# Attention on one Trainium2 core: the query maxima in four parts per image, 32 pairs ahead of the scores, with one half-slot of scores per part

## The chip, the cores and the metric

One core of one Trainium2 chip runs the whole program. The metric is device time in microseconds (us) of one execution. The engines that matter are TensorE (PE, matmuls into PSUM), VectorE (DVE), ScalarE (ACT), GpSimd (POOL) and SyncE (SP), whose queue issues the DMAs. Each engine executes its own instructions in order and waits on semaphores.

## What is computed

The program is a convolution block, an attention block and a small mixture of experts on x of shape (16, 32, 56, 56). The change is in the attention alone. Cut to that:

```python
# t: tokens of an image, 3136 x 32, after the convolution block; Ln over channels
q, k, v = x @ Wq + bq, x @ Wk + bk, x @ Wv + bv
scores = einsum('bqd,bkd->bqk', q, k) / sqrt(32)      # 16 images, 3136 x 3136
attn = softmax(scores, axis=-1)
out = einsum('bqk,bkd->bqd', attn, v)                 # then residuals and experts
```

## The kernel before

`build_program` runs three blocks, one after the other: `prepare` (convolution, norms, the fp16 stacks of keys and queries in DRAM), `attend` and `finish` (division by the softmax sum, experts). Only `attend` is changed.

`attend` goes through N = 16 images. The 3136 tokens are NC = 25 chunks of 128, of which the last is a half chunk of 64; NF = 24 are full. Queries are also cut in NT = 7 tiles of 448 columns. For a stable softmax each query's maximum over all keys is needed before its exponentials. So all scores are computed twice:

- **Maxima** (`maxima`, L908 on PE and L1018 on DVE). A unit is one chunk of 128 queries against one tile of 448 keys: one matmul into one of the three PSUM banks of `psX` and one DVE reduction (L1027) to one column of `XM` (or `XE`, half chunk). Two units are a pair; its two matmuls use the two halves of the array's rows (`US` on partitions 0 to 63, `UH` on 64 to 127) and run side by side. An image has 172 units, XPAIRS = 86 pairs. A pair waits until DVE has freed its banks (`x_done`, at least the first reduction of the pair before it).
- **Turn** (`turn_max` L929, `max_parts` L1029, `max_halves` L1036), once per image: DVE takes the maximum over the 7 tiles of all 24 chunks (L1032) and of the half chunk (L1034), PE transposes the result (L933), DVE copies it (L1039), joins the halves (L1041) and splits it in two fp16 terms (L1045, L1047). SP then writes them with four DMAs (`max_rows`, L867 and L868) as extra rows into the query stack `US`, so that the score matmul subtracts the maximum by itself.
- **Scores** (`scores`, L890). A slot is two matmuls of 128 keys by 448 queries in one of the two slot buffers of `psS`, and one exponential of 896 columns on ACT (L995) into the ring `PR` of 6. Slot number `at` waits until the exponential of slot `at - 2` is done (`p_ready`, L895). The half chunk of keys of a whole image is two slots (L899, four banks), with exponentials L990 into `PL`.
- **Sums** (`sums`, L935). Two slots of four key chunks are a quad. Four groups of 32 columns of the array work side by side into `psV` (L941, fp32). After the 6th quad of a tile the half chunk is added with 64-row weights (L947), and ACT copies `psV` to `O` (`keep`, L1002).

The order is written out by hand. Before the first scores stand the 86 pairs of image 0 and 12 pairs of image 1. Then 16 x 43 steps follow. A step s on PE is: two slots of scores, one pair, the sums of the step before (not in step 0 of an image), one pair. The two half-chunk slots of the next image are the slots of step 42. The pairs run 98 ahead (one image and AHEAD = 6 steps), so the last 49 steps have none. The turn of image n + 1 stands behind the first pair of step 37 of image n. SP's queue runs `max_rows(n + 1)`, `store(n)`, `load(n + 3)` per image. POOL has no work in `attend`.

Of the kernel before, what the change touches and what calls it, by code (L numbers as in the profile page):

```python
# [16 lines left out]
P = 128  # L17
# [765 lines left out]
def attend(nc, scr):  # L783
# [3 lines left out]
    with ExitStack() as ctx:  # L787
# [6 lines left out]
        def sem(name):  # L794
# [12 lines left out]
        LOADS = 6  # L807
        KS, US, UH = sb("KS", [P, B, T], F16), sb("US", [P, B, T], F16), sb("UH", [P, B, T], F16)
        V = sb("V", [P, B, NC, C])
        O = sb("O", [P, B, T])  # L810
        PR = sb("PR", [P, PRS, 2, TILE])
        PL = sb("PL", [P, 2, 4, TILE])
        XM = sb("XM", [P, NT, NF])
        XE = sb("XE", [P, 4])
        negm = sb("negm", [P, NC])
        mt = sb("mt", [NC, P])
        mrow = sb("mrow", [NC, 2, P], F16)
# [6 lines left out]
        names = "c_in s_full p_ready p_used v_full x_full x_done negm_ready mrow_ready m_in o_ready order"  # L824
        (c_in, s_full, p_ready, p_used, v_full, x_full, x_done, negm_ready, mrow_ready, m_in, o_ready,
         order) = map(sem, names.split())
# [4 lines left out]
        def first_place(m):  # L831
            return 0 if m == 0 else 2 * XPAIRS + (m - 1) * (2 * XPAIRS + 1)

        def place(m, pair):
            return first_place(m) + 2 * pair + (m >= 1 and pair >= 1)

        def turn_place(m):
            return first_place(m + 1) + (2 if m + 1 < N else 0)


# [3 lines left out]
        def pairs_of(n, s):  # L844
            m, first = (n + 1, 2 * (s + AHEAD)) if s + AHEAD < STEPS else (n + 2, 2 * (s + AHEAD - STEPS))
            return [(m, first), (m, first + 1)] if m < N else []

        def turns(n, s):
            return s + AHEAD == STEPS and n + 1 < N

        @block.sync
        def _(sp):
            def load(n):
                b = n % B
                val = scr["val"][n]
                for dst, src in ((KS[:, b], scr["ks"][n]), (US[:, b], scr["us"][n]),
                                 (UH[HALF:P, b], scr["us"][n, 0:HALF]),
                                 (V[:, b, 0:NF].rearrange("p k c -> p (k c)"), val[:, 0:NF * C]),
                                 (V[0:HALF, b, NF], val[0:HALF, NF * C:NC * C]),
                                 (V[HALF:P, b, NF], val[0:HALF, NF * C:NC * C])):  # L860
                    sp.dma_start(dst, src).then_inc(k_in[b], 16)

            def max_rows(n):
                sp.wait_ge(mrow_ready, n + 1)
                for h in range(2):
                    row = US[C * (2 * h + 1):C * (2 * h + 1) + 1, n % B]
                    sp.dma_start(row[:, 0:TF].rearrange("a (k c) -> a k c", k=NF), mrow[1:NC, h]).then_inc(m_in, 16)  # L867
                    sp.dma_start(row[:, TF:T], mrow[0:1, h, 0:HALF]).then_inc(m_in, 16)  # L868
# [8 lines left out]
            max_rows(0)  # L877
            for n in range(N):
                if n + 1 < N:
                    max_rows(n + 1)  # L880
                store(n)
                if n + B < N:
                    sp.wait_ge(v_full, (n + 1) * NT)
                    load(n + B)
# [4 lines left out]
        def _(pe):  # L889
            def scores(n, i):  # L890
                b, at = n % B, n * SU + i
                if i == 0:
                    pe.wait_ge(m_in, 64 * (n + 1))
                if at >= 2:
                    pe.wait_ge(p_ready, at - 1)  # L895
                for j in range(2):
                    if i < 2:
                        for h, t in enumerate(half_tiles(2 * i + j)):
                            last = nc.tensor.matmul(psS[HALF * h:HALF * h + HALF, i, j, 0:TILE], KS[:, b, TF:T],  # L899
                                                    US[:, b, t * TILE:(t + 1) * TILE], start=True, stop=True)  # L900
                    else:
                        t, c = divmod(i - 2, NF // 2)
                        c = 2 * c + j
                        last = nc.tensor.matmul(psS[:, i % 2, j, 0:TILE], KS[:, b, c * P:(c + 1) * P],  # L904
                                                US[:, b, t * TILE:(t + 1) * TILE], start=True, stop=True)
                last.then_inc(s_full, 1)

            def maxima(m, pair):  # L908
                b, at = m % B, place(m, pair)
                if pair == 0:  # L910
# [3 lines left out]
                for j in range(2):  # L914
                    u = (US, UH)[j][HALF * j:HALF * j + HALF, b]
                    k = KS[HALF * j:HALF * j + HALF, b]
                    o = psX[:, (at + j) % 3, 0:TILE]
                    if pair < 2:
                        for h, t in enumerate(half_tiles(2 * pair + j)):
                            last = nc.tensor.matmul(o[HALF * h:HALF * h + HALF], u[:, TF:T], k[:, t * TILE:(t + 1) * TILE],  # L920
                                                    start=True, stop=True)
                    else:
                        t, c = divmod(pair - 2, NF // 2)
                        c = 2 * c + j
                        last = nc.tensor.matmul(o, u[:, c * P:(c + 1) * P], k[:, t * TILE:(t + 1) * TILE],  # L925
                                                start=True, stop=True)
                    last.then_inc(x_full, 1)

            def turn_max(m):  # L929
                at = turn_place(m)  # L930
                pe.wait_ge(x_done, at - 2)
                pe.wait_ge(negm_ready, 2 * m + 2)
                nc.tensor.transpose(psX[0:NC, at % 3, 0:P], negm[:], ident[:]).then_inc(x_full, 1)  # L933

            def sums(n, q4):  # L935
                b, (t, k) = n % B, divmod(q4, QUADS)
                pe.wait_ge(p_ready, n * SU + 2 * q4 + 4)
                if k == 0 and n * NT + t >= 1:
                    pe.wait_ge(o_ready, n * NT + t)
                for q in range(G):  # L940
                    last = nc.tensor.matmul(psV[C * q:C * q + C, 0:TILE], V[:, b, G * k + q, :],  # L941
                                            PR[:, (2 * q4 + q // 2) % PRS, q % 2, :], start=(k == 0), stop=(k == QUADS - 1))
                last.then_inc(p_used, 1)
                if k == QUADS - 1:
                    a, w = HALF * (t % 2), TILE // G
# [6 lines left out]
            def ahead(n, s):  # L952
                pairs = pairs_of(n, s)
                if pairs:
                    maxima(*pairs[0])
                if turns(n, s):
                    turn_max(n + 1)

            def behind(n, s):
                pairs = pairs_of(n, s)  # L960
                if pairs:
                    maxima(*pairs[1])

            pe.wait_ge(c_in, 16)
            for pair in range(XPAIRS):
                maxima(0, pair)
            for s in range(STEPS - AHEAD, STEPS):
                ahead(-1, s)
                behind(-1, s)
            scores(0, 0)  # L970
            scores(0, 1)
            for n in range(N):
                for s in range(STEPS):
                    for i in (2 * s + 2, 2 * s + 3):
                        if i < SU:
                            scores(n, i)
                        elif n + 1 < N:
                            scores(n + 1, i - SU)
                    ahead(n, s)
                    if s >= 1:  # L980
                        sums(n, s - 1)
# [552 lines left out]
```

## Time and profile before

| what | us |
|---|---|
| median of 3 runs | 3082.78 (3080.33 to 3083.63) |
| profiled execution, own time | 3085.89 |
| its span | 3084.1 |
| first maxima matmul of `attend` | at 774.49 |
| first score matmul | at 899.58 |
| last pair of maxima on DVE, no more from here | 2453.2 |
| end of the last `keep` | 2548.12 |

Times inside the span are counted from its start. `attend`'s own work is thus 125.09 us of maxima alone, 1553.62 us of steps with maxima, 94.92 us of steps without. "Idle before" in brackets in a timeline row is time in which that engine had nothing to do, and what ended it. PEld is the load of weights, which overlaps matmuls. Rows of equal instructions in a run are merged (x4 are four), and the duration shown of a matmul holds its way through the array, so the start of the next group, not a row's own duration, tells how long PE was held.

### The profile page before, as it was taken

What the parts mean: (1) busy time and instruction counts of PE and PEld (TensorE: products, weight loads), DVE (VectorE), ACT (ScalarE), POOL (GpSimd) and SP (SyncE); (2) the same over time, 40 slices, a digit from 0 to 9 for tenths busy, and PEclk for the clock granted to TensorE, in tenths of its full rate; (3) what the DMA queues carried; (4) which work ended last, traced back from release to release, by engine and by line L of the source; (5) the groups of instructions that cost most, each with busy time, mean ns of one, the idle gap of its engine ahead of it and who ended that gap; (6) DMA issues with size and microseconds to landing.
All of it is one profiled execution on the core that took longest, in us unless ns stands there. A gap on an engine that the chain in (4) does not pass through costs nothing. (4 is left out here: it accounts for less than half of the span.)

```text
span 3084.1 us, 48223 instructions
## 1 busy us (share of the span) xinstructions
PE 2487.4 (81%) x18582; PEld 995.0 (32%) x18582; DVE 2402.0 (78%) x4213; ACT 1653.8 (54%) x2170; POOL 273.4 (9%) x260
## 2 busy tenths in 40 slices
PE   1846467483469999999999999999999994877786
PEld 0423132231012222222222222222222224766664
DVE  4455546455899999999999999999999803888887
ACT  0233243334027777777777777777777791333332
POOL 0000000000000000000000000000000000545455
PEclk9978778785569999999999999999999995666666
DMA  5585765813200111011101110110110003122220
GB/s 129 116 197 151 178 160 155 209 70 152 69 1 1 53 53 54 1 53 54 53 2 54 53 36 18 53 53 14 40 53 22 4 19 131 64 71 88 70 87 21
DMA packets 55030, 220.95 MB, mean 72 GB/s; under 512 B 13478, under 2 KB 26402, under 8 KB 46114
## 3 DMA queue, kind: packets, MB, share of 16 engines
q1 hardware_dynamic: 53354, 214.13, 23.9%
q10 hardware_dynamic: 1464, 3.95, 0.4%
q8 instruction: 137, 2.24, 0.3%
q14 instruction: 75, 0.61, 0.1%
HBM read 81.67 MB, written 74.60 MB: 51 GB/s over the span
## 5 line engine op out<-in xcount | busy, mean ns | idle before, releaser
L1027 DVE TENSOR_REDUCE at_XM<-at_psX 128x1 f32<-128x448 f32 x2688 | 1552.4, 620 | 66.6 <-PE at_psX L925 39.4
L995 ACT ACTIVATE at_PR<-at_psS 128x896 f32<-128x896 f32 x1344 | 1159.5, 914 | 368.2 <-PE at_psS L904 365.9
L941 PE MATMUL at_psV<-at_PR,at_V 128*32 128x448 f32 x5376 | 644.4, 551 | 0.5 <-ACT at_PR L995 0.5
L904 PE MATMUL at_psS<-at_US,at_KS 128*128 128x448 f16 x2688 | 629.8, 355 | 2.5 <-ACT at_PR L995 0.9
L925 PE MATMUL at_psX<-at_KS,at_US 64*128 64x448 f16 x1344 | 501.2, 373 | 83.3 <-DVE at_XM L1027 76.6
L925 PE MATMUL at_psX<-at_KS,at_UH 64*128 64x448 f16 x1344 | 501.3, 373 | 0.0
L925 PEld LDWEIGHTS at_psX<-at_KS,at_US 64*128 64x128 f16 x1344 | 125.1, 93 | 750.2 <-DVE at_XM L1027 718.2
L904 PEld LDWEIGHTS at_psS<-at_US,at_KS 128*128 128x128 f16 x2688 | 205.0, 98 | 287.9 <-ACT at_PR L995 140.8
L1327 POOL TENSOR_TENSOR fi_WE<-fi_WE 128x256 f32<-128x256 f32 (+1 forms) x224 | 213.0, 980 | 172.5 <-DVE fi_WE L1381 171.6
L1333 POOL TENSOR_TENSOR fi_T<-fi_T,fi_RES 128x800 f32<-128x800 f32 x16 | 30.0, 1875 | 1918.1 <-DVE fi_T L1396 1918.1
L326 PE MATMUL psA<-sb_stacks,sb_lhs 128*32 128x448 f32 x1568 | 174.2, 574 | 23.5 <-DMA sb_stacks<-sb_T 10.5
L1200 PE MATMUL fi_psO<-fi_wv,fi_SUMS 128*128 128x33 f32 x800 | 143.3, 352 | 36.9 <-DVE fi_wz L1485 31.9
L1381 DVE TENSOR_TENSOR fi_WE<-fi_psE,fi_WT 128x512 f32<-128x512 f32 (+1 forms) x208 | 133.0, 666 | 43.9 <-PE fi_psE L1227 33.9
L1227 PE MATMUL fi_psE<-fi_wz,fi_ZS 128*128 128x256 f16 x400 | 104.5, 380 | 74.2 <-DVE fi_WE L1381 73.9
L1200 PEld LDWEIGHTS fi_psO<-fi_wv,fi_SUMS 128*128 128x128 f32 x800 | 142.6, 279 | 41.0 <-DVE fi_wz L1485 32.2
L941 PEld LDWEIGHTS at_psV<-at_PR,at_V 128*32 128x32 f32 x5376 | 105.8, 108 | 142.1 <-issue 136.0
L285 PE MATMUL psA<-sb_stacks,sb_lhs 128*32 128x448 f32 x448 | 51.0, 617 | 117.8 <-DMA sb_stacks<-sb_Xp 117.8
L925 PEld LDWEIGHTS at_psX<-at_KS,at_UH 64*128 64x128 f16 x1344 | 125.0, 93 | 0.0
L298 PE MATMUL psT<-sb_ident,sb_stacks 128*124 128x128 f32 x448 | 67.1, 292 | 66.1 <-ACT sb_TT L435 66.1
L1298 ACT ACTIVATE fi_SQ<-fi_XH 128x800 f32<-128x800 f32 x16 | 13.9, 870 | 188.4 <-DVE fi_XH L1416 188.4
L990 ACT ACTIVATE at_PL<-at_psS 128x896 f32<-128x896 f32 x32 | 27.6, 914 | 144.8 <-PE at_psS L899 144.8
L679 DVE SCALAR_TENSOR_TENSOR sb_X<-sb_T,sb_w7e,sb_X 128x3136 f32<-128x3136 f32 x20 | 69.8, 3491 | 39.3 <-ACT sb_T L424 38.1
(185 smaller groups left out, 2060.6 us busy)
## 6 DMA issues: line engine op xcount, KB each, us to landing
sb_stacks<-sb_Xp SPq DMA_DIRECT2D x64, 496.8 KB, 12.3
sb_stacks<-sb_T SPq DMA_DIRECT2D x64, 443.0 KB, 8.1
sums<-at_O SPq DMA_DIRECT2D x16, 1568.0 KB, 6.2
fi_SUMS<-sums SPq DMA_DIRECT2D x16, 1568.0 KB, 6.6
at_KS<-key_stacks SPq DMA_DIRECT2D x16, 784.0 KB, 7.8
at_US<-query_stacks SPq DMA_DIRECT2D x16, 784.0 KB, 9.6
key_stacks<-sb_KS SPq DMA_DIRECT2D x13, 784.0 KB, 3.9
query_stacks<-sb_YU SPq DMA_DIRECT2D x13, 784.0 KB, 3.6
```

What stands on the lines that cost most here:

```text
L298: last = nc.tensor.transpose(psT[0:GR, u % 2, q * P:(q + 1) * P], XS[:, n, a:a + GR], ident[:])
L326: last = nc.tensor.matmul(o, w, v, start=(j == 0), stop=(j == 6))
L679: last = nc.vector.scalar_tensor_tensor(out=x3, in0=yrows(T2[:], YTOP, i, H), scalar=w7e[:, i:i + 1], in1=x3, op0=ALU.mult, op1=ALU.add)
L904: last = nc.tensor.matmul(psS[:, i % 2, j, 0:TILE], KS[:, b, c * P:(c + 1) * P], US[:, b, t * TILE:(t + 1) * TILE], start=True, stop=True)
L925: last = nc.tensor.matmul(o, u[:, c * P:(c + 1) * P], k[:, t * TILE:(t + 1) * TILE], start=True, stop=True)
L941: last = nc.tensor.matmul(psV[C * q:C * q + C, 0:TILE], V[:, b, G * k + q, :], PR[:, (2 * q4 + q // 2) % PRS, q % 2, :], start=(k == 0), s ...
L995: nc.scalar.activation(PR[:, (i - 2) % PRS], psS[:, i % 2, :, 0:TILE], ACT.Exp).then_inc(p_ready, 1)
L1027: nc.vector.tensor_reduce(o, psX[:, (at + j) % 3, 0:TILE], AX.X, ALU.max).then_inc(x_done, 1)
L1200: last = nc.tensor.matmul(psO[:, h, q * (C + 1):(q + 1) * (C + 1)], SUMS[:, b, a:a + P], wv[:], start=True, stop=True)
L1227: last = nc.tensor.matmul(psE[:, u % 2, j * EC:(j + 1) * EC], ZS[:, b, a:a + P], wz16[:, 0:EC], start=True, stop=True)
L1327: return nc.gpsimd.tensor_tensor(WE[:, s, 0:h, 0:w], WE[:, s, 0:h, 0:w], WE[:, s, h:2 * h, 0:w], ALU.add)
L1381: nc.vector.tensor_tensor(WE[:, u // 2, :, q:q + j].rearrange("p e k c -> p k e c"), psE[:, u % 2, 0:j * EC].rearrange("p (k e c) -> p k e ...
```

## The change

Only `attend` differs.

- **Steps.** 42 per image (was 43): S0, first pair, sums of two steps before (LAG = 2, across images), further pairs, S1, where S0 and S1 are the two slots of the step. At steps 0, 12, 24, 36 a half-slot stands ahead of S0 (`half_scores`): two matmuls of 64 keys by 448 queries in one bank, one exponential of 448 columns. It takes a number in the same ring of two, and waits for `m_in`. The ring `PR` has 8 places.
- **Maxima.** Units of an image are ordered in four parts: 7 chunks x 7 tiles three times (49 units each), then 3 chunks x 7 and the 4 units of the half chunk (25). LEAD = 32 pairs stand ahead of the first scores. 86 pairs over 42 steps are two per step, and three in steps 20 and 41.
- **Turns.** Four per image, each behind the pair that follows the part's last one: `max_parts`, transpose, copy (`max_turned`). The split in fp16 terms moves from DVE to POOL (`rows`), and SP writes two DMAs per part (four for the last).
- **Half chunk.** `V` gets one more chunk, so that it lies with zeros in the other 64 rows; the last matmuls of a tile are of 128 rows (were 64). A memset at the start stands ahead of SP's first loads.
- **SP's queue**: `store(n - 1)` and `load(n + 2)` stand behind the second `max_rows` of image n.

```diff
-        STEPS = NT * QUADS + 1
-        SU = 2 * STEPS
-        XPAIRS = 2 * STEPS
-        AHEAD = 6
-        PRS = 6
+        STEPS = NT * QUADS
+        PARTS = 4
+        PC = 2 * TILE // P
+        PSTEPS = 2 * QUADS
+        SLOTS = 2 * STEPS + PARTS
+        UNITS = NF * NT + PARTS
+        XPAIRS = UNITS // 2
+        LEAD = 32
+        LAG = 2
+        PRS = 8
...
+        def pairs_of(n, s):
+            q = n * STEPS + s
+            a, z = (min(LEAD + k * XPAIRS // STEPS, N * XPAIRS) for k in (q, q + 1))
+            return [divmod(g, XPAIRS) for g in range(a, z)]
...
+        def slot(n, s, j):
+            return n * SLOTS + 2 * s + s // PSTEPS + 1 + j
+        def half_slot(n, p):
+            return n * SLOTS + p * (2 * PSTEPS + 1)
...
+            sp.wait_ge(zeroed, 1)
             for n in range(B):
                 load(n)
...
+            def half_scores(n, p):
+                b, at = n % B, half_slot(n, p)
+                pe.wait_ge(m_in, rows_in(n, p))
                 if at >= 2:
                     pe.wait_ge(p_ready, at - 1)
+                for h, t in enumerate(half_tiles(p)):
+                    last = nc.tensor.matmul(psS[HALF * h:HALF * h + HALF, at % 2, 0, 0:TILE], KS[:, b, TF:T],
+                                            US[:, b, t * TILE:(t + 1) * TILE], start=True, stop=True)
                 last.then_inc(s_full, 1)
...
+            def scores(n, s, i):
+                b, at, (t, c) = n % B, slot(n, s, i), divmod(2 * s + i, NF // 2)
+                if at >= 2:
+                    pe.wait_ge(p_ready, at - 1)
...
-            def turn_max(m):
-                at = turn_place(m)
+            def turn_max(m, p):
+                at = turn_place(m, p)
                 pe.wait_ge(x_done, at - 2)
-                pe.wait_ge(negm_ready, 2 * m + 2)
+                pe.wait_ge(negm_ready, turned_parts(m, p))
...
-                        last = nc.tensor.matmul(psV[C * q:C * q + C, q * w:(q + 1) * w], V[a:a + HALF, b, NF, :],
-                                                PL[a:a + HALF, n % 2, t // 2, q * w:(q + 1) * w], start=False, stop=True,
+                        last = nc.tensor.matmul(psV[C * q:C * q + C, q * w:(q + 1) * w], V[:, b, NF + t % 2, :],
+                                                PL[:, t // 2, q * w:(q + 1) * w], start=False, stop=True,
...
                 for s in range(STEPS):
+                    pairs = pairs_of(n, s)
+                    if s % PSTEPS == 0:
+                        half_scores(n, s // PSTEPS)
+                    scores(n, s, 0)
+                    if len(pairs) >= 1:
+                        maxima(*pairs[0])
+                    q = n * STEPS + s - LAG
+                    if q >= 0:
+                        sums(*divmod(q, STEPS))
+                    for pair in pairs[1:]:
+                        maxima(*pair)
+                    scores(n, s, 1)
...
+        @block.gpsimd
+        def _(pool):
+            def rows(m, p):
...
+                nc.gpsimd.tensor_copy(mrow[0:h, a, 0], mt[0:h, a]).then_inc(order, 1)
+                pool.wait_ge(order, k + 1)
+                nc.gpsimd.tensor_tensor(mrow[0:h, a, 1], mt[0:h, a], mrow[0:h, a, 0], ALU.subtract).then_inc(mrow_ready, 1)
```

On PE, before, the half chunk of keys of an image (L899: eight half-size matmuls, four banks) stands where a step's two slots stand (L904); L925 is a pair of maxima, L941 the sums:

```order
L904 MATMUL at_psS<-at_US,at_KS 128x448 x4
L925 MATMUL at_psX<-at_KS,at_US 128x448
L925 MATMUL at_psX<-at_KS,at_UH 128x448
L941 MATMUL at_psV<-at_PR,at_V 32x448 x4
L925 MATMUL at_psX<-at_KS,at_US 128x448
L925 MATMUL at_psX<-at_KS,at_UH 128x448
L899 MATMUL at_psS<-at_US,at_KS 64x448 x8
```

On PE now, around step 12 of image 0 (L961 scores, L952 the half-slot, L981 maxima, L999 sums):

```order
L999 MATMUL at_psV<-at_PR,at_V 32x448 x4
L981 MATMUL at_psX<-at_KS,at_US 128x448
L981 MATMUL at_psX<-at_KS,at_UH 128x448
L961 MATMUL at_psS<-at_US,at_KS 128x448 x2
L952 MATMUL at_psS<-at_US,at_KS 64x448 x2
L961 MATMUL at_psS<-at_US,at_KS 128x448 x2
L981 MATMUL at_psX<-at_KS,at_US 128x448
```

The half-slot now stands between S1 of one step and S0 of the next, four times per image, so three slots follow one another where two did.

On DVE, before, one turn of an image (L1027 the reductions):

```order
L1027 TENSOR_REDUCE at_XM<-at_psX 128x1 x168
L1032 TENSOR_REDUCE at_negm<-at_XM 128x24
L1034 TENSOR_REDUCE at_negm<-at_XE 128x1
L1027 TENSOR_REDUCE at_XE<-at_psX 128x1 x2
L1039 COPY at_mt<-at_psX 25x128
L1041 TENSOR_TENSOR at_mt<-at_mt 1x64
L1045 CAST at_mrow<-at_mt 25x128
L1047 TENSOR_TENSOR at_mrow<-at_mt,at_mrow 25x128
```

On DVE now, the last two of the four turns of an image (L1094 the reductions):

```order
L1094 TENSOR_REDUCE at_XM<-at_psX 128x1 x48
L1105 TENSOR_REDUCE at_negm<-at_XM 128x7
L1094 TENSOR_REDUCE at_XM<-at_psX 128x1 x2
L1113 COPY at_mt<-at_psX 7x128
L1094 TENSOR_REDUCE at_XM<-at_psX 128x1 x18
L1094 TENSOR_REDUCE at_XE<-at_psX 128x1 x4
L1104 TENSOR_REDUCE at_negm<-at_XE 128x1
L1105 TENSOR_REDUCE at_negm<-at_XM 128x3
L1094 TENSOR_REDUCE at_XM<-at_psX 128x1 x2
L1113 COPY at_mt<-at_psX 4x128
L1116 TENSOR_TENSOR at_mt<-at_mt 1x64
```

A turn is shorter, and there are four of them. On PE, step 20 of image 0, one with three pairs, ends with two pairs side by side and a turn (L991):

```order
L999 MATMUL at_psV<-at_PR,at_V 32x448 x4
L981 MATMUL at_psX<-at_KS,at_US 128x448
L981 MATMUL at_psX<-at_KS,at_UH 128x448
L981 MATMUL at_psX<-at_KS,at_US 128x448
L981 MATMUL at_psX<-at_KS,at_UH 128x448
L991 MATMUL at_psX<-at_ident,at_negm 7x128
L961 MATMUL at_psS<-at_US,at_KS 128x448 x4
```

Before, two pairs without scores or sums between them stood once per image, in step 0.

## Rows read from the trace of the kernel before

**Rows 1.** The page: busy time, granted clock in 40 slices, the exponentials' group (mean ns)
```profile
PE 2487.4 (81%) x18582; PEld 995.0 (32%) x18582; DVE 2402.0 (78%) x4213; ACT 1653.8 (54%) x2170; POOL 273.4 (9%) x260
...
PEclk9978778785569999999999999999999995666666
...
L995 ACT ACTIVATE at_PR<-at_psS 128x896 f32<-128x896 f32 x1344 | 1159.5, 914 | 368.2 <-PE at_psS L904 365.9
```

**Rows 2.** Windows: maxima alone, steps with maxima, one image, steps without
```profile
core 0: us, PE busy (x) PEld busy (x) DVE busy (x) ACT busy (x) POOL busy (x), PEclk, DMA share, GB/s
774.49:899.58 125.09, 54.79 (x205) 10.47 (x205) 113.45 (x200) 0.00 (x0) 0.00 (x0) 0.50 0.12 35
899.58:2453.20 1553.62, 1527.53 (x11076) 438.25 (x11074) 1494.38 (x2641) 1160.99 (x1384) 0.00 (x0) 1.00 0.11 36
1515.00:1619.43 104.43, 102.64 (x750) 29.45 (x753) 100.61 (x179) 78.01 (x94) 0.00 (x0) 1.00 0.12 40
2453.20:2548.12 94.92, 90.46 (x643) 20.39 (x641) 2.19 (x8) 86.28 (x104) 0.00 (x0) 1.00 0.05 18
```

**Rows 3.** Timeline, steps 42 and 0: start, duration, engine, line, [idle before]
```profile
1525.95 0.95 PE L899 MATMUL at_psS<-at_US,at_KS 128*64 128x448 f16 x8
...
1527.13 0.96 PE L941 MATMUL at_psV<-at_PR,at_V 128*32 128x448 f32 x8
...
1528.02 0.40 PE L947 MATMUL at_psV<-at_PL,at_V 64*32 64x112 f32 x8
...
1528.34 0.36 PE L925 MATMUL at_psX<-at_KS,at_US 64*128 64x448 f16 x1
...
1528.64 0.93 PE L904 MATMUL at_psS<-at_US,at_KS 128*128 128x448 f16 x4
...
1529.23 1.73 ACT L995 ACTIVATE at_PR<-at_psS 128x896 f32<-128x896 f32 x2 [0.21 <-PE at_psS L904]
...
1529.50 0.36 PE L925 MATMUL at_psX<-at_KS,at_US 64*128 64x448 f16 x1
...
1530.58 0.36 PE L925 MATMUL at_psX<-at_KS,at_US 64*128 64x448 f16 x1 [0.72 <-DVE at_XM L1027]
```

**Rows 4.** Timeline, the turn of one image
```profile
1513.64 0.38 PE L920 MATMUL at_psX<-at_KS,at_US 64*64 64x448 f16 x2
...
1514.06 0.48 DVE L1032 TENSOR_REDUCE at_negm<-at_XM 128x24 f32<-128x168 f32 x1
1514.45 0.15 DVE L1034 TENSOR_REDUCE at_negm<-at_XE 128x1 f32<-128x4 f32 x1
1514.63 1.16 DVE L1027 TENSOR_REDUCE at_XE<-at_psX 128x1 f32<-128x448 f32 x2
...
1514.75 0.27 PE L933 MATMUL at_psX<-at_ident,at_negm 128*25 128x128 f32 x1 [0.72 <-DVE at_negm L1034]
...
1515.71 0.27 DVE L1039 COPY at_mt<-at_psX 25x128 f32<-25x128 f32 x1
...
1515.85 0.38 PE L920 MATMUL at_psX<-at_KS,at_US 64*64 64x448 f16 x2
...
1517.45 0.36 PE L925 MATMUL at_psX<-at_KS,at_US 64*128 64x448 f16 x1 [0.36 <-DVE at_XE L1027]
```

**Rows 5.** Timeline, steps without maxima
```profile
2491.91 1.17 PE L904 MATMUL at_psS<-at_US,at_KS 128*128 128x448 f16 x4
2492.53 0.11 PEld L904 LDWEIGHTS at_psS<-at_US,at_KS 128*128 128x128 f16 x2 [0.50 <-ACT at_PR L995]
```

**Rows 6.** Groups of instructions on POOL, shapes apart
```profile
L1333 POOL TENSOR_TENSOR fi_T<-fi_T,fi_RES 128x800 f32<-128x800 f32 x16 | 30.0, 1875 | 1918.1 <-DVE fi_T L1396 1918.1
...
L1327 POOL TENSOR_TENSOR fi_WE<-fi_WE 128x128 f32<-128x128 f32 x16 | 9.1, 571 | 0.0
```

**Rows 7.** One line (SP, L867): ns min, median, max of an issue
```profile
L867 SPq DMA_DIRECT2D at_US<-at_mrow x32: 758/766/867, 887.1 to 2457.6; - x32
```

**Rows 8.** The page's DMA issues: size each, us to landing
```profile
out<-fi_OUT SPq DMA_DIRECT2D x64, 96.0 KB, 1.8
```

More of the change, by code:

```diff
@@ L827, in attend, with chunks_of @@
         o_out = [sem(f"o_out{b}") for b in range(B)]
         block = ctx.enter_context(nc.Block())
[L831 to L838, printed above, removed]
+        LC = NF - (PARTS - 1) * PC
+        def chunks_of(p):
+            return PC if p < PARTS - 1 else LC + 1
@@ new lines, in unit, with last_pair, place, turn_place @@
+        def unit(u):
+            p = min(u // (PC * NT), PARTS - 1)
+            t, j = divmod(u - p * PC * NT, PC if p < PARTS - 1 else LC)
+            return (PC * p + j, t) if t < NT else (NF, u - NF * NT)
+        def last_pair(p):
+            return ((p + 1) * PC * NT - 1) // 2 if p < PARTS - 1 else XPAIRS - 1
+        def place(m, i):
+            return (m * (UNITS + PARTS) + 2 * i + sum(last_pair(p) + 1 < i for p in range(PARTS - 1))
+                    - (m >= 1 and i == 0))
+        def turn_place(m, p):
+            if p < PARTS - 1:
+                return place(m, last_pair(p) + 1) + 2
+            return place(m + 1, 0) + 2 if m + 1 < N else place(m, XPAIRS - 1) + 2
@@ L848, in turns, with rows_in @@
-        def turns(n, s):
-            return s + AHEAD == STEPS and n + 1 < N
+        def rows_in(n, p):
+            return 16 * (n * ROWS + (2 * (p + 1) if p < PARTS - 1 else ROWS))
         @block.sync
@@ L874, in _ @@
             sp.dma_start(ident[:], scr["ident"]).then_inc(c_in, 16)
+            sp.wait_ge(zeroed, 1)
             for n in range(B):
                 load(n)
-            max_rows(0)
             for n in range(N):
[L879 to L884, printed above, removed]
+                for p in range(PARTS):
+                    max_rows(n, p)
+                    if p == 1 and n >= 1:
+                        store(n - 1)
+                        if n - 1 + B < N:
+                            sp.wait_ge(v_full, n * NT)
+                            load(n - 1 + B)
+            store(N - 1)
             for b in range(B):
@@ L970, in _ @@
-            scores(0, 0)
-            scores(0, 1)
+            pe.wait_ge(c_in, 16)
+            for m, i in first_pairs():
+                maxima(m, i)
             for n in range(N):
                 for s in range(STEPS):
[L974 to L981, printed above, removed]
-                    behind(n, s)
+                    pairs = pairs_of(n, s)
[10 more added lines that the diff above has]
+                    scores(n, s, 1)
@@ L997, in keep, with exponentials @@
+            def exponentials(n, s, i):
+                at, f = slot(n, s, i), n * 2 * STEPS + 2 * s + i
+                act.wait_ge(s_full, at + 1)
+                if f >= PRS:
+                    act.wait_ge(p_used, (f - PRS) // 2 + 1)
+                nc.scalar.activation(PR[:, f % PRS], psS[:, at % 2, :, 0:TILE], ACT.Exp).then_inc(p_ready, 1)
             def keep(n, t):
@@ L1049, in step @@
-            def step(n, s):
-                pairs = pairs_of(n, s)
-                if turns(n, s):
-                    max_parts(n + 1)
-                    dve.wait_ge(negm_ready, 2 * n + 4)
-                if pairs:
-                    maxima(*pairs[0])
-                if turns(n, s):
-                    max_halves(n + 1)
-                if pairs:
-                    maxima(*pairs[1])
-            for pair in range(XPAIRS):
-                maxima(0, pair)
-            for s in range(STEPS - AHEAD, STEPS):
-                step(-1, s)
+                    o = XE[:, t:t + 1] if c == NF else XM[:, t, c:c + 1]
@@ L1065, in _ @@
+            nc.vector.memset(V[HALF:P, :, NF], 0.0)
+            nc.vector.memset(V[0:HALF, :, NC], 0.0).then_inc(zeroed, 1)
+            for m, i in first_pairs():
+                maxima(m, i)
             for n in range(N):
                 for s in range(STEPS):
-                    step(n, s)
+                    for m, i in pairs_of(n, s):
+                        maxima(m, i)
 def finish(nc, wts, scr, out):
```

204 lines of the change are left out of this document (105 added, 99 removed).

## The prediction

> **What bounds the kernel now.** Read the windows first [rows 2]. `attend` has three stretches. In the first, 125.09 us with maxima alone, PE works at the lower clock (0.50, so 1.2 GHz) and is busy 54.79 us; DVE is busy 113.45. 98 pairs and one turn: some 1.27 us a pair. In the last, 94.92 us for 49 steps without maxima, ACT and PE share the pace. Between lie 1553.62 us at the full clock, with both PE and DVE near the top (1527.53 and 1494.38), and there the question is which of the two holds the other.
>
> The timeline answers it [rows 3]. From start to start, sums take 0.89 (1527.13 to 1528.02), the half chunk's sums 0.32, a pair 0.30 (1528.34 to 1528.64), two slots of scores 0.86 (1528.64 to 1529.50). One step is 0.86 + 0.30 + 0.89 + 0.30 = 2.35, without a gap for anybody. DVE could do two reductions in 1.08 (the two that start at 1514.63 give way to the copy at 1515.71) [rows 4], 2.16 per step. So PE sets the pace, and whatever holds PE adds to the time in full; DVE's reserve of 0.19 per step buys nothing. The image checks this: 104.43 [rows 2], less 7 x 0.32 for L947 and 1.5 for the turn (below), is 100.7, over 43 steps 2.34. I use 2.34.
>
> **The change, part by part.** Everything is summed against the profiled execution, span 3084.1, own time 3085.89; the difference then goes onto the median of 3082.78.
>
> *Stretch one: 98 pairs become 32.* 32 x 1.27 = 40.6, one smaller turn at the lower clock 0.8, and the memset ahead of the first loads, which no row prices: between 0 and 0.5, taken 0.2 (two small DVE instructions). 41.6 against 125.1: **-83.5**. It hides nothing else, since nothing else ran there.
>
> *Stretch three.* Steps without maxima: 1376 pairs, less 32, at 86 per 42 steps are gone after 656.4 of 672 steps, so 15.6 are left instead of 49. Before, 94.9 over 49 steps is 1.94; the fixed part is the last turn and the last sums and copy, some 4 us, leaving 1.86 a step. 15.6 x 1.86 + 4 + 0.6 for one half-slot = 33.6: **-61.3**.
>
> *Stretch two, the plain steps.* 656.4 instead of 639 steps of 2.34: +40.7. The order inside (S0, pair, sums, pair, S1) is the same ring S S P V P as before, cut at another place; S1 and the next S0 stand side by side as two slots did. Sums two steps back and 8 places in `PR` only loosen a wait that PE did not have. The first two steps have no sums: -1.8 (2 x 0.89); before, step 0 of 15 images had none but had two pairs side by side, which cancel (-0.89 + 0.78).
>
> *Pairs side by side.* The second must wait for DVE's first reduction: 1529.50 to 1530.58 is 1.08, not 0.30 [rows 3]. 1344 pairs in the loop, 1313 of them in twos, leave 31 third pairs: 31 x 1.08 = **+33.5**.
>
> *The half-slots.* This is the large term. S1, half-slot, S0 follow one another in a ring of two, with nothing between S1 and S0 but the two small matmuls of the half-slot. S0 waits until S1's exponential is done (`p_ready`). From a slot's start to its exponential's 0.59 (1528.64 to 1529.23) [rows 3], the exponential 0.91 [rows 1], the way back to PE 0.06, as from DVE in the turn (1514.63 + 1.16 = 1515.79, PE at 1515.85) [rows 4]: 1.56 from S1 to S0. Without a half-slot S0 comes after 0.39 (half of 0.86, less the change of shape). So each costs 1.17, and the matmuls of the half-slot disappear in it. That PE does wait in this way is in the steps without maxima: a slot's weights at 2492.53 come 0.62 after the slot before, 0.50 of it idle until ACT [rows 5]. 64 of them, 63 in this stretch: +73.7. Taken off: step 43 with its half block of 0.88 (1525.95 to 1526.83, which is 1527.13 less a pair) [rows 3], already gone with the count of steps. The lowest price would be two matmuls and two changes of shape, 0.4; the highest 1.56.
>
> *The turns.* Before: pair at 1513.64, transpose at 1514.75 (1.11, not 0.30), pair at 1515.85 (1.10, with 0.90 of sums in it), pair at 1517.45 (1.60, not 1.16, for DVE had four small instructions on its hands) [rows 4]: 0.81 + 0.20 + 0.44 = 1.45. A turn now has one reduction of 49 elements, between 0.15 (4 elements) and 0.48 (168): 0.24. The transpose then comes 0.8 after its pair, excess 0.5, and 0.2 for itself; DVE's copy (0.27) ends before the next pair's data is there, so the 0.44 goes. 0.72 for the first two parts, 0.83 in step 20, where the turn follows side by side pairs, 0.85 for the last with its two reductions: 0.78 on average (0.65 to 0.95). 63 x 0.78 = 49.1 against 14 x 1.45 = 20.3: **+28.8**. DVE's copies and reductions, some 0.7 per turn, lie beside PE's work.
>
> *Half chunk's sums.* 109 x against 104 x 0.32. L947's weights were 64 rows high, now they are 128 like those of the sums before them. Between matmuls of one shape the rows show no gap (four of scores in 0.86, 0.19 each and 0.10 at the end), and 0.10 at each change of shape. The sums' end before L947 has this 0.10 too, so it should go: 109 x 0.23 = 25.1 against 104 x 0.32 = 33.3, **-8.2**; +1.6 if the gap has another cause. I take the -8.2, because every such gap in rows 3 stands at a change of shape and none elsewhere. The Trainium skill (TensorEngine Tiling (Array Packing), section Key Properties) says that a change of tiling mode, not just of the tile, drains TensorE. By that rule the sum is the one taken; without it, it would be 10 higher; no row before shows a tile's last sums without the change.
>
> *The rows' way to `US`.* New on POOL: two instructions per part of at most 7 x 128. Not in this trace; nearest are 0.57 (128x128) and, far above, 1.88 (128x800) [rows 6]; below zero is excluded, since POOL had no work here. From the transpose: DVE's copy ends at +1.23 (1515.98 against 1514.75) [rows 4], POOL 0.1 + 0.57 + 0.1 + 0.57, SP two issues of 0.77 [rows 7], the second landing 1.8 after its start [rows 8]: 5.2 us. PE reaches the half-slot 7.5 us after the transpose (the rest of step 39 after it, 0.2 + 0.89 + 0.30 + 0.39, two steps and one third pair; for the second and third part three steps and 0.6). So no wait, with 2.3 to spare; at POOL's upper price the way takes 7.8 and 48 half-slots wait 0.3: +14. The Trainium skill (GPSIMD Engine Reference, section Key points) says POOL's SBUF interfaces contend with DVE instructions that read two SBUF inputs; DVE has one such here (the join of the halves), and no run yet shows both at once.
>
> DVE loses 0.5 us of fp16 work per image, which was beside PE already except for the 0.44 counted above. `store` and `load` behind the second `max_rows` have 50 steps until their data is needed, and `o_ready` has then long come: nothing. `keep` falls between the exponentials of a step, where ACT has 0.6 to spare: nothing.
>
> **Sum.** -83.5 - 61.3 + 40.7 - 1.8 + 33.5 + 73.7 + 28.8 - 8.2 = +21.9, and the start-up of the loop is alike. With the uncounted half pair and roundings I take +23: span 3107, own time 3109, **median 3106**.
>
> **The rivals.**
> *DVE holds the pace, not PE.* Then PE has room to catch up and the half-slots are hidden. For it: 100.61 busy of 104.43 [rows 2]. Against: after the turn's hold PE falls back at once to its step, never a shorter one, and reductions side by side take 0.54. It would give: no half-slot term (-74), no L947 (-25): 3007, clearly faster. It decides where DVE's step exceeds 2.34. Chance 0.07.
> *Half of the hold is made good*, because pairs or turns fall together with it and wait only once: -23 from the half-slots and turns: 3083, no change. The places (steps 0, 12, 24 against turns at 9 steps after) lie apart, against it. Chance 0.06.
> *The rows come late.* POOL or the small DMAs take over 7.5 us from the transpose; each us beyond it costs 48 us (48 half-slots). At 8 us 3130, at 9 us 3178. For it: nobody has timed POOL on these shapes; against: 2.3 us of room. Chance 0.08.
> *The clock falls* in the new holds: PE went from 0.50 to 1.00 with the first scores and kept 1.00 through the turn's holds of 0.7 us and the steps without maxima [rows 1, 2]; the new holds are 0.9. A step at 1.2 GHz is nearer 4.2 us than 2.34, so one such step per half-slot would be +118, 3220. Chance 0.01.
> The forecast itself: 0.78.
>
> **How the numbers follow.** The forecast's own spread: turns -8 to +11, half-slots -8 to +8, L947 up to +10, stretch one and three 3 either way: 3092 to 3122. The two cases below it hold 0.13, the two above 0.09. 3086 to 3128 takes in the forecast's spread whole and the nearer ends of the cases beside it, and leaves out less than two tenths. About 0.2% (6 us) can be told from no change. Faster 0.08, same 0.07, slower 0.85.
>
> **What would show it.** First scores near 816, not 899.6. Steps of 2.34 between half-slots. At each half-slot PE idle 0.7 to 0.9 until ACT, S0 1.56 after S1. Pairs side by side 1.08 twice an image. An image of 42 steps takes 104.43 - 2.34 (a step fewer) + 2 x 1.08 (third pairs) + 4 x 1.17 + 1.7 (turns) - 0.6 (L947), near 110. `m_in` waited for nowhere. The last maxima near 2536, the end of `attend` near 2571. Wrong, if images take 105 or less, or if half-slots wait for a DMA.

## The result

Median 3101.66 us (3098.76 to 3103.46) after the change, 3082.83 (3080.33 to 3083.63) before: ratio 1.0062, 95% interval 1.0044 to 1.0079. The change makes the kernel slower, by 18.8 us. The prediction gave 3106, and +23. One run of the kernel before, on the chip of e9 and e10, was in a slow state (3993.99 us at a mean clock of 0.55) and stands in no figure here; all its other runs lie between 3076.6 and 3087.0.

The profiled execution spans 3101.5 us, 17.4 more than before. The windows of the changed kernel, in the order of [rows 2]: maxima alone, steps with maxima, one image, steps without maxima (length; busy us and instructions of each engine; granted clock). As in [rows 2], the steps with maxima end where DVE starts its last reduction.

```profile
core 0: us, PE busy (x) PEld busy (x) DVE busy (x) ACT busy (x) POOL busy (x), PEclk, DMA share, GB/s
775.40:815.87 40.47, 18.06 (x66) 3.43 (x67) 36.15 (x64) 0.00 (x0) 0.70 (x2) 0.50 0.35 103
815.87:2531.07 1715.20, 1616.49 (x11672) 472.46 (x11670) 1576.52 (x2843) 1225.89 (x1485) 43.42 (x124) 1.00 0.10 34
1506.65:1616.15 109.50, 103.25 (x749) 30.23 (x748) 100.86 (x183) 78.46 (x95) 2.80 (x8) 1.00 0.11 38
2531.07:2566.09 35.02, 32.06 (x233) 7.59 (x233) 1.41 (x6) 29.09 (x36) 0.70 (x2) 1.00 0.01 1
```

The start shrank from 125.09 to 40.47, the end from 94.92 to 35.02, and the steps between grew from 1553.62 to 1715.20. An image takes 109.50 instead of 104.43, though it has one step fewer. PE's busy time in it hardly moved (103.25 against 102.64): 5.1 us longer, 0.6 of it work, the rest PE standing still. The groups of the page say on whom it stands (busy us, mean ns; idle before, releaser):

```profile
L1094 DVE TENSOR_REDUCE at_XM<-at_psX 128x1 f32<-128x448 f32 x2688 | 1550.9, 619 | 146.9 <-PE at_psX L981 124.6
L1045 ACT ACTIVATE at_PR<-at_psS 128x896 f32<-128x896 f32 x1344 | 1166.6, 915 | 486.1 <-PE at_psS L961 484.0
L961 PE MATMUL at_psS<-at_US,at_KS 128*128 128x448 f16 x2688 | 639.7, 356 | 44.5 <-ACT at_PR L1045 44.1
...
L981 PE MATMUL at_psX<-at_KS,at_US 64*128 64x448 f16 x1344 | 490.5, 365 | 62.8 <-DVE at_XM L1094 46.7
```

By the same groups of the page before, the score matmuls waited 0.9 us for ACT in the whole run; they wait 44.1 now. DVE, whose reductions had 66.6 us of idle time ahead of them, is idle 146.9: it has not become the bound, it waits for a PE that is held.

The timeline of a half-slot (start, duration, engine, line, [idle before, releaser]) shows each:

```profile
1506.17 0.55 PE L961 MATMUL at_psS<-at_US,at_KS 128*128 128x448 f16 x2
...
1506.65 0.38 PE L952 MATMUL at_psS<-at_US,at_KS 128*64 128x448 f16 x2
1506.76 0.92 ACT L1045 ACTIVATE at_PR<-at_psS 128x896 f32<-128x896 f32 x1 [0.62 <-PE at_psS L961]
1507.58 0.54 ACT L1038 ACTIVATE at_PL<-at_psS 128x448 f32<-128x448 f32 x1
...
1507.73 0.55 PE L961 MATMUL at_psS<-at_US,at_KS 128*128 128x448 f16 x2 [0.70 <-ACT at_PR L1045]
...
1508.62 1.16 DVE L1094 TENSOR_REDUCE at_XM<-at_psX 128x1 f32<-128x448 f32 x2 [1.19 <-PE at_psX L981]
```

S1 starts at 1506.17, the half-slot at 1506.65, S0 at 1507.73, when the exponential that began at 1506.76 is done: 1.56 from S1 to S0. All 63 half-slots behind the first read 1.56. And the turn in step 20, behind the third pair (1529.68, 1.14 after the second):

```profile
1528.54 0.36 PE L981 MATMUL at_psX<-at_KS,at_US 64*128 64x448 f16 x1
...
1529.68 0.36 PE L981 MATMUL at_psX<-at_KS,at_US 64*128 64x448 f16 x1 [0.78 <-DVE at_XM L1094]
...
1530.19 0.25 DVE L1105 TENSOR_REDUCE at_negm<-at_XM 128x7 f32<-128x49 f32 x1
...
1530.58 0.27 PE L991 MATMUL at_psX<-at_ident,at_negm 128*7 128x128 f32 x1 [0.54 <-DVE at_negm L1105]
...
1530.69 0.92 PE L961 MATMUL at_psS<-at_US,at_KS 128*128 128x448 f16 x4
...
1531.41 0.27 DVE L1113 COPY at_mt<-at_psX 7x128 f32<-7x128 f32 x1
...
1531.75 0.28 POOL L1075 CAST at_mrow<-at_mt 7x128 f16<-7x128 f32 x1 [30.77 <-DVE at_mt L1113]
...
1532.11 0.42 POOL L1077 TENSOR_TENSOR at_mrow<-at_mt,at_mrow 7x128 f16<-7x128 f32 x1
1532.56 1.56 SPq L916 DMA_DIRECT2D at_US<-at_mrow x2
```

### The profile page after: what moved, and what is told of

The parts are those of the page before. It is cut to its first block and busy times, and to the rows that moved or that the text cites. A ratio compares the mean times of both kernels' runs of the same rounds, so it can differ in the third digit from the quotient of the medians.

```text
span 3101.5 us, 48948 instructions
## 1 busy us (share of the span) xinstructions
PE 2478.5 (80%) x18630; PEld 1006.6 (32%) x18630; DVE 2406.2 (78%) x4279; ACT 1661.4 (54%) x2202; POOL 318.1 (10%) x388
## 5 line engine op out<-in xcount | busy, mean ns | idle before, releaser
L1094 DVE TENSOR_REDUCE at_XM<-at_psX 128x1 f32<-128x448 f32 x2688 | 1550.9, 619 | 146.9 <-PE at_psX L981 124.6
L961 PE MATMUL at_psS<-at_US,at_KS 128*128 128x448 f16 x2688 | 639.7, 356 | 44.5 <-ACT at_PR L1045 44.1
L999 PE MATMUL at_psV<-at_PR,at_V 128*32 128x448 f32 x5376 | 645.2, 552 | 0.1
L981 PE MATMUL at_psX<-at_KS,at_US 64*128 64x448 f16 x1344 | 490.5, 365 | 62.8 <-DVE at_XM L1094 46.7
L981 PE MATMUL at_psX<-at_KS,at_UH 64*128 64x448 f16 x1344 | 490.5, 365 | 0.0
L981 PEld LDWEIGHTS at_psX<-at_KS,at_US 64*128 64x128 f16 x1344 | 124.6, 93 | 741.3 <-DVE at_XM L1094 672.6
L961 PEld LDWEIGHTS at_psS<-at_US,at_KS 128*128 128x128 f16 x2688 | 205.8, 98 | 309.4 <-ACT at_PR L1045 176.9
L1075 POOL CAST at_mrow<-at_mt 7x128 f16<-7x128 f32 x64 | 18.0, 281 | 1739.4 <-DVE at_mt L1113 1739.4
L999 PEld LDWEIGHTS at_psV<-at_PR,at_V 128*32 128x32 f32 x5376 | 105.8, 108 | 137.0 <-issue 132.4
L981 PEld LDWEIGHTS at_psX<-at_KS,at_UH 64*128 64x128 f16 x1344 | 124.6, 93 | 0.0
L646 DVE TENSOR_REDUCE sb_lsum<-sb_TK 128x25 f32<-128x800 f32 x13 | 12.8, 985 | 110.3 <-DMA sb_TK<-tokens 89.8
```

The costliest lines, as they stand in the source:

```text
L961: last = nc.tensor.matmul(psS[:, at % 2, k, 0:TILE], KS[:, b, (2 * c + k) * P:(2 * c + k + 1) * P], US[:, b, t * TILE:(t + 1) * TILE], sta ...
L1094: nc.vector.tensor_reduce(o, psX[:, (at + j) % 3, 0:TILE], AX.X, ALU.max).then_inc(x_done, 1)
```

## The experiments

The theory (A): PE's order sets the pace, every hold of it adds in full; the lead gives back about 60 us, and the holds at half-slots, turns and third pairs cost more. The rivals: DVE sets the pace (B), DVE's added work at the turns is what costs (C), the gap around L947 has another cause (D). From e7 on, a theory of the turns is added (E): it is their place in the ring of three banks that costs, together with DVE's insertions. All times are medians of 4 or 5 runs, ratios against the kernel before on the same chip. "Image" is the time from one tile's copy (`keep`) to the same tile's copy one image later, its median.

| kernel | us | ratio (95%) | image, us |
|---|---|---|---|
| changed kernel | 3101.66 | 1.0062 (1.0044 to 1.0079) | 109.50 |
| e1: half-slots behind the sums | 3044.91 | 0.9880 (0.9863 to 0.9896) | 106.15 |
| e2: turns late | 3098.72 | 1.0053 (1.0036 to 1.0070) | 109.39 |
| e3: e1 and e2 | 3043.89 | 0.9881 (0.9863 to 0.9898) | 106.03 |
| e4: e1, third pairs beside half-slots | 3039.90 | 0.9850 (0.9833 to 0.9866) | 105.83 |
| e10: e4 mended | 3031.75 | 0.9832 (0.9816 to 0.9847) | 105.23 |
| e5: changed kernel, 98 pairs ahead | 3165.35 | 1.0259 (1.0242 to 1.0276) | 109.28 |
| e6: before, last sums of 128 rows | 3068.77 | 0.9955 (0.9938 to 0.9972) | 103.49 (43 steps) |
| e7: e1, turns off the ring of three | 3015.46 | 0.9774 (0.9758 to 0.9791) | 104.20 |
| e8: e7 and e4 | 3013.68 | 0.9769 (0.9753 to 0.9785) | 104.10 |
| e9: all, mended | 3005.66 | 0.9743 (0.9729 to 0.9757) | 103.52 |

**e1, the half-slots behind the sums.** The half-slot's number in the ring and its place on PE and ACT move between S0 and S1, and its wait for `m_in` to the S0 ahead of it.

```diff
-                    if s % PSTEPS == 0:
-                        half_scores(n, s // PSTEPS)
                     scores(n, s, 0)
...
                         sums(*divmod(q, STEPS))
+                    if s % PSTEPS == 0:
+                        half_scores(n, s // PSTEPS)
```

> The changed kernel with each half-slot moved from ahead of S0 to behind the sums of its step, so that S0, half-slot, S1 never follow one another without work between. Theory A (PE sets the pace, and the ring of two holds S0 until S1's exponential is done): the 1.56 us from S1 to S0 becomes 0.39 and the half-slot costs its own matmuls and changes of shape, 0.39 instead of 1.17: 63 x 0.78 = 49 us less than 3101.7, so 3052 (3045 to 3060). Rival B (DVE sets the pace, or the hold only moves to another wait): 3095 to 3102.

Measured 3044.91. The timeline of e1 shows the same half-slot without a hold: it starts 0.89 after the sums and gives way to the pair after 0.31.

```profile
1510.61 0.96 PE L1000 MATMUL at_psV<-at_PR,at_V 128*32 128x448 f32 x8
1511.50 0.38 PE L951 MATMUL at_psS<-at_US,at_KS 128*64 128x448 f16 x2
1511.81 0.36 PE L982 MATMUL at_psX<-at_KS,at_US 64*128 64x448 f16 x1
...
1512.11 0.96 PE L962 MATMUL at_psS<-at_US,at_KS 128*128 128x448 f16 x4
```

Theory A holds and B falls: an image is 3.35 shorter, 4 x 0.84 where 0.78 was expected. That accounts for 52 of the 57 us (15.6 images), and the result lies just under its range; the profiled execution of e1 also reached `attend` 5.3 us earlier (first pair at 770.14 against 775.41), in a block that is the same in both, so that much may be chance. This one hold is larger than the whole loss of 19 us.

**e6, one part of the change on the kernel before.** `V` has its 26th chunk, zeros, and the memset; nothing else.

```diff
-                        last = nc.tensor.matmul(psV[C * q:C * q + C, q * w:(q + 1) * w], V[a:a + HALF, b, NF, :],
-                                                PL[a:a + HALF, n % 2, t // 2, q * w:(q + 1) * w], start=False, stop=True,
+                        last = nc.tensor.matmul(psV[C * q:C * q + C, q * w:(q + 1) * w], V[:, b, NF + t % 2, :],
+                                                PL[:, n % 2, t // 2, q * w:(q + 1) * w], start=False, stop=True,
```

> The kernel before with one part of the change alone: the half chunk's last sums with weights of 128 rows (zeros in the other 64) and the memset ahead of the loads. Theory A (a gap of about 0.1 us stands at each change of the array's shape): 112 x 0.135 = 15 us less, and 0.9 more for the later loads: 3069 (3064 to 3074). Rival D (the gap belongs to something else, such as the wait for the weights): 3081 to 3085.

Measured 3068.77, 14 less than before. An image fell by 0.94, 7 x 0.134. In its timeline the sums give way after 0.77 where they took 0.89 [rows 3], at the place where the array's shape no longer changes:

```profile
1505.41 0.96 PE L942 MATMUL at_psV<-at_PR,at_V 128*32 128x448 f32 x8
1506.18 0.38 PE L948 MATMUL at_psV<-at_PL,at_V 128*32 128x112 f32 x8
```

D (3081 to 3085) falls. Twice the rows for the same columns cost nothing that shows (0.31 for the half chunk's sums, 0.32 before).

**e5, the lead alone.** LEAD = 98, one `m_in` semaphore per part.

```diff
-        LEAD = 32
+        LEAD = 98
```

> The changed kernel with 98 pairs ahead of the scores, as before the change, instead of 32 (and one semaphore per part for SP's rows); all else as changed. It prices the lead alone. Theory A: 66 pairs more at the start (+83.4), 32.2 steps with maxima fewer in the loop (-84.0 at 109.5 per 42 steps), 32.2 steps more without maxima at 1.86 (+60): +59 on 3101.7, 3161 (3150 to 3172). Rival (the shorter lead brings nothing of its own, because what leaves the start comes back at the end): 3098 to 3106.

Measured 3165.35, 64 more than the changed kernel. Its start is 126.3 (774.73 to 901.01) and its end 99.3 (2529.13 to 2628.41), both near those of before, and its image 109.28. So the shorter lead is worth 64 us, and everything else in the change costs 81 (3165.35 against 3084.32 on its chip).

**e2 and e3, the turns late.** On PE the transpose is issued ahead of the next pair instead of behind its own.

```diff
                 b, at = m % B, place(m, i)
+                if m or i:
+                    for part in turns_at(*divmod(m * XPAIRS + i - 1, XPAIRS)):
+                        turn_max(*part)
```

> The changed kernel with each turn's transpose moved on PE from behind its pair to ahead of the next pair, with sums or scores between, so that DVE's reduction of the parts is done when PE comes to it. Theory A: a turn costs PE its transpose, 0.11, and perhaps 0.1 for DVE's copy ahead of the next reduction, instead of 0.72: 63 x 0.5 = 32 us less, 3070 (3062 to 3078). Rival C (DVE's extra work of 0.6 us per turn is what costs, wherever PE meets it): 3095 to 3102.

> Both edits together. Theory A: the holds lie at different places and add up, 81 us less: 3021 (3010 to 3032). Rival: once PE is held less, DVE's steps (0.54 per reduction and the turns' work) take over and the gains don't add: 3040 to 3055.

Both missed: 3098.72 and 3043.89, no gain from the move that can be told from none. Both lie where the rivals had put them (C, and DVE taking over), so these two times alone speak for DVE's work as the cost; e7 is what tells C and E apart. The timeline of e2 shows what PE meets (step 20):

```profile
1527.64 0.27 PE L995 MATMUL at_psX<-at_ident,at_negm 128*7 128x128 f32 x1
1528.31 0.27 DVE L1117 COPY at_mt<-at_psX 7x128 f32<-7x128 f32 x1
...
1528.45 0.36 PE L984 MATMUL at_psX<-at_KS,at_US 64*128 64x448 f16 x1 [0.54 <-DVE at_XM L1098]
```

The transpose (1527.64) no longer waits, but the pair behind it does, 0.54 us. The transpose takes one of the three banks. The next pair therefore needs both banks of the pair before, so both of its reductions, and these began late because DVE did the reduction of the parts first. The hold changed its name from transpose to pair. At three of the four turns of an image it is 1.09 to 1.19 from the slot of scores ahead of the transpose to the pair behind it, where a step without a turn has 0.47.

**e7, the turns off the ring.** The transposes go into columns 448 to 511 of `psV`, behind the next sums, and ACT copies them.

```diff
-                nc.tensor.transpose(psX[0:chunks_of(p), at % 3, 0:P], negm[:, p, 0:chunks_of(p)], ident[:]).then_inc(x_full, 1)
+                for h in range(2):
+                    last = nc.tensor.matmul(psV[C * h:C * h + c, TILE:512], negm[:, p, 0:c],
+                                            ident[:, HALF * h:HALF * h + HALF], start=True, stop=True,
+                                            skip_group_check=True)
+                last.then_inc(t_full, 1)
...
+                    nc.scalar.activation(mt[0:c, k % 2, HALF * h:HALF * h + HALF], psV[C * h:C * h + c, TILE:512],
+                                         ACT.Copy).then_inc(t_done, 1)
```

> e1_half_mid with the turns off the ring of three: the transposes go, as two matmuls of 64 columns behind the next sums, into the unused last columns of psV, and ACT copies them (DVE keeps the reduction of the parts and the join of the halves). In e2 the later transpose gained nothing. Theory E: a turn's 0.7 us is the place it takes in the ring of three banks (the next pair waits for both reductions of the pair before, not one) together with DVE's two insertions of 0.28; off the ring and with one insertion a turn costs 0.2 to 0.4: 63 x 0.4 = 25 us less than 3044.9, 3020 (3010 to 3030). Rival C (DVE's time in total is what counts): only the copy's 0.3 per turn goes, and the added matmuls come: 3030 to 3040.

Measured 3015.46, 29 less than e1: a turn fell by 0.49 (image 1.95 shorter). It lies in E's range, and C alone would have given half of it at most. E names the bank and DVE's copy together, and how the 0.49 splits between them was not tried apart. In e7 and e8 the transposes stand among the sums of a tile in the same bank, and the tile's sums come out changed; the time is of the same instructions in the same order. In e9 they stand behind a tile's last sums, and nothing is changed. What in `psV` is lost in between was not looked into.

**e4, e10 and e8, third pairs beside the half-slots.** Third pairs move from steps 20 and 41 to 12 and 36; in e4 and e8 every half-slot follows the second pair.

```diff
-            a, z = (min(LEAD + k * XPAIRS // STEPS, N * XPAIRS) for k in (q, q + 1))
+            a, z = (min(LEAD + 2 * k + (k + 29) // STEPS + (k + 5) // STEPS, N * XPAIRS) for k in (q, q + 1))
...
-                    for pair in pairs[1:]:
+                    for pair in pairs[1:2]:
+                        maxima(*pair)
+                    if s % PSTEPS == 0:
+                        half_scores(n, s // PSTEPS)
+                    for pair in pairs[2:]:
                         maxima(*pair)
```

> e1_half_mid (half-slots behind the sums) with the third pairs moved from steps 20 and 41 to steps 12 and 36, where the order is S0, pair, sums, pair, half-slot, third pair, S1. Theory A: the third pair holds PE for 1.08 us after the second one in any case, and the half-slot's 0.31 now lies inside of that: 32 x 0.31 = 10 us less than e1's 3044.9, so 3035 (3029 to 3040). Rival (holds of PE don't overlap with other work, each is paid on its own): 3042 to 3048.

> e7_turn_psv and e4_third together. Theory A: they add up, 3009 (2998 to 3020). Rival: DVE takes over as the bound (2.16 us per step of two pairs and its insertions): no less than e7 alone, 3018 or more.

3039.90 and 3013.68, both inside their ranges, but half or less of the gain expected (5 of 10 us in e4 over e1, 2 of some 10 in e8 over e7). The timeline of e4, first at a step with three pairs, then at one with two:

```profile
1437.94 0.36 PE L982 MATMUL at_psX<-at_KS,at_US 64*128 64x448 f16 x1
...
1438.23 0.38 PE L951 MATMUL at_psS<-at_US,at_KS 128*64 128x448 f16 x2
...
1439.02 0.36 PE L982 MATMUL at_psX<-at_KS,at_US 64*128 64x448 f16 x1 [0.41 <-DVE at_XM L1097]
```

```profile
1408.42 0.38 PE L951 MATMUL at_psS<-at_US,at_KS 128*64 128x448 f16 x2
...
1408.74 0.55 PE L962 MATMUL at_psS<-at_US,at_KS 128*128 128x448 f16 x2
1408.85 0.54 ACT L1041 ACTIVATE at_PL<-at_psS 128x448 f32<-128x448 f32 x1 [0.45 <-PE at_psS L951]
...
1409.45 0.55 PE L962 MATMUL at_psS<-at_US,at_KS 128*128 128x448 f16 x2 [0.16 <-ACT at_PL L1041]
```

With three pairs the idea works: from the second to the third pair it is 1.08 with or without the half-slot inside. With two, half-slot, S1 and S0 are again three in a row: the next S0 waits for the half-slot's exponential (1409.45, not 1409.13), 0.33 lost twice per image. e10 puts the half-slot between second and third pair where there are three, and behind the sums elsewhere.

> e4_third with the half-slot behind the sums in steps 0 and 24 and between second and third pair in steps 12 and 36 only. Theory A: 32 x 0.33 = 10 us less than e4's 3039.9, and 32 x 0.31 less than e1's 3044.9: 3033 (3029 to 3037). Rival (third pair and half-slot do not overlap; e4's 5 us were chance): 3040 to 3045.

Measured 3031.75, 13 less than e1 and 8 less than e4. The rival falls.

**e9, all of it.** LEAD = 36, turns behind a tile's last sums, half-slots as in e10, the wait for the memset only ahead of the loads of `V`. Against e7, on PE:

```diff
                         sums(*divmod(q, STEPS))
-                        turn_pending()
+                        if q % QUADS == QUADS - 1:
+                            turn_pending()
```

> e7's turns in the unused columns of psV, now only behind the last sums of a tile, so that no sums are under way in that bank (36 pairs ahead instead of 32, for the place); third pairs at steps 12 and 36 with the half-slot between second and third pair there, and behind the sums in steps 0 and 24; only the loads of V wait for the memset. In e4_third the half-slots of steps 0 and 24 stood behind the second pair, next to S1 and S0, and the ring of two held PE 0.33 again. Theory A: 3015.5 (e7) less 31 x 0.31 = 10, less 0.9, plus 3.6 for four pairs: 3008 (3002 to 3014). Rival (DVE is the bound by now): 3012 to 3020, as e8.

Measured 3005.66, ratio 0.9743 (0.9729 to 0.9757): 77 us less than before and 96 less than the changed kernel. It lies in the range of theory A and under that of the rival (3012 to 3020); four edits stand in it together, so it prices none of them by itself. A turn in e9:

```profile
976.00 0.38 PE L1007 MATMUL at_psV<-at_PL,at_V 128*32 128x112 f32 x8
976.19 0.28 PE L986 MATMUL at_psV<-at_ident,at_negm 128*7 128x64 f32 x4
976.40 0.36 PE L977 MATMUL at_psX<-at_KS,at_US 64*128 64x448 f16 x1
...
976.52 0.45 ACT L1073 ACTIVATE at_mt<-at_psV 7x64 f32<-7x64 f32 x2 [0.29 <-PE at_psV L986]
```

The transposes take 0.21 of PE (976.19 to 976.40), no pair waits behind them, and they add 0.10: from the half chunk's sums to the pair it is 0.40 (976.00 to 976.40) with them and 0.31 without. DVE's reduction of a part is still felt one step earlier, where a pair waits for it:

```profile
1698.81 0.93 PE L957 MATMUL at_psS<-at_US,at_KS 128*128 128x448 f16 x4
1698.99 0.25 DVE L1135 TENSOR_REDUCE at_negm<-at_XM 128x7 f32<-128x49 f32 x1
...
1699.82 0.09 PEld L977 LDWEIGHTS at_psX<-at_KS,at_US 64*128 64x128 f16 x1 [0.52 <-DVE at_XM L1124]
```

The pair comes 1.01 after the scores instead of 0.86. Three of the four turns of an image have this, 0.08 to 0.19 each, so DVE's work for the turns is not wholly off the path.

## Why the prediction was right, step by step

- **PE sets the pace.** Right. Plain steps are 2.34 in the changed kernel as before; e1 gave back what PE's hold had cost.
- **Stretch one, -83.5.** Measured 125.09 to 40.47, -84.6, and the first pair 0.9 later than in the trace of before (775.41 against 774.5), where 0.2 was taken for the memset and 0.5 was the upper end. The 0.9 says nothing of the memset: with the same memset the first pair of other runs came between 770.14 (e1) and 776.11 (e10).
- **Stretches two and three.** +161.6 and -59.9, together +101.7; forecast +167 (all terms of stretch two) and -61.3, together +105.
- **Half-slots, 1.17 each.** Right to the hundredth: 1.56 from S1 to S0. e1 brought 0.84 of it back; the half-slot's own work is 0.31 to 0.33 and not 0.39.
- **Turns, 0.78 each.** 0.68 on average. From the pair ahead of the transpose to what follows it, less the 0.30 without a turn: 0.60 for two parts, 0.70 in step 20 (1529.68 to 1530.69), 0.80 for the last part, where sums follow. The term was oversized by the transpose, which takes 0.11 ahead of scores (1530.58 to 1530.69) and 0.20 only ahead of sums. The parts' reduction is 0.25, as interpolated (0.24). 63 x 0.10 is 6 us of the difference.
- **Third pairs, 1.08.** Right in step 41; 1.14 in step 20, where a turn follows, 1 us in all.
- **Half chunk's sums.** 0.23 against 0.32 was taken for each; e6 gives 0.134 less, for both sides of the gap shrank (0.77 and 0.31). The sign was right, and so was the cause, by e6. 5 us of the difference. The Trainium skill (TensorEngine Tiling (Array Packing), section Key Properties) says that a change of tiling mode drains TensorE; the trace agrees, in that it shows a price at the change.
- **The rows' way to `US`.** No half-slot waits for `m_in`. POOL's instructions are 0.28 and 0.42, under the 0.57 that was the nearest row and was taken; SP's two issues 1.56. The rival of late rows did not come.
- **The clock** stayed at 1.00 through holds of 0.7 us, once it was there.
- **"The start-up of the loop is alike."** Wrong, by some 4 us. The granted clock stood at 0.50 for 3.0 us behind the first scores before, and for 12.3 now (the first window is of the kernel before, the second of the changed one, and the two rows below are its PE):

```profile
899.58:902.59 3.01, 2.75 (x13) 0.81 (x12) 1.16 (x2) 1.80 (x3) 0.00 (x0) 0.50 0.00 0
815.87:828.18 12.31, 10.88 (x38) 2.39 (x36) 8.09 (x14) 5.52 (x7) 0.00 (x0) 0.50 0.00 0
```

```profile
817.25 0.55 PE L981 MATMUL at_psX<-at_KS,at_US 64*128 64x448 f16 x1
...
818.52 0.55 PE L981 MATMUL at_psX<-at_KS,at_US 64*128 64x448 f16 x1 [0.71 <-DVE at_XM L1094]
```

From the first scores to the first pair at the full clock (828.21) it is 12.3 us, and 6.9 at the prediction's prices (1.17 + 3 x 2.34 - 1.8 + 0.47): 5.4 more. Before, the half block and step 0 (899.58 to 904.32) took 4.7 where those prices give 3.1: 1.6 more. Not all of it is the clock: the term -1.8 for the first two steps left out that without sums their pairs stand side by side (1.27 apart here), 1.6 by the prediction's own price of 0.78. When the clock rises is in part chance: 8.6 us behind the first scores in e1 (810.58 to 819.14) and 4.8 in e3 (813.18 to 818.02), which start with the same order of scores and pairs.
- **The lead.** The prediction has no term for it alone. From the same rows, with the image of 109.5, e5 was expected at +59 and gave +64.

So the mechanism held, and the difference between +23 and +18.8 is small terms of both signs: turns and the half chunk's sums would have taken off 11, and the start-up of the loop gave some 4 back. What is left, some 3 us, can't be told from noise: the medians of the kernel before lie between 3082.83 and 3084.32, single runs of the changed kernel 4.7 apart, and `prepare` alone began `attend` anywhere from 770.1 to 776.4 in these traces. That the total came so near is partly luck.

## What to carry to other kernels

A shorter lead paid here what was counted for it, but the pieces that it needs (more turns, more and smaller slots, an odd pair) land on the engine that has no reserve, and each of them stands beside something in a ring: count the ring before placing them. In this ring of two, a third user in a row waited for the whole way through matmul and exponential, however small it was (1.17 us for 0.31 us of work); between sums and a pair it cost its work alone. When a hold only changes its name after a move, as in e2, look for the resource that both names share, and take the work off that ring.

## What the runs showed of the hardware

Weights of 128 rows, half of them zeros, were quicker than those of 64 rows, as a change of the array's shape fell away and matmuls of more rows cost nothing more: 0.134 us per place in e6. The rows of scores show the price of such a change with the type of data unchanged: two matmuls give way to two of the same shape after 0.39, and to a half-slot of another shape after 0.48 (1506.17 to 1506.65). POOL's cast and subtraction of 7 x 128 took 0.28 and 0.42 us, under its 128 x 128 operation of 0.57 [rows 6]. And matmuls that start a new group in the free columns of a bank, between the accumulating matmuls of another, went with changed sums (e7, e8), and behind the last of them without (e9); that place was not varied alone, and the mechanism not looked into.
